# Weight sums moved from GpSimd to VectorE, later roundings, and x added to the scan result by accumulating DMAs

### What is the reference?

```python
xn = layernorm(x)                                   # x: (8, 4096, 1024) f32
g, v, d = xn @ Wg + bg, xn @ Wv + bv, xn @ Wd + bd  # 1024 x 1024 each
a = 0.001 + 0.998 * sigmoid(d)
h = linear_scan(sigmoid(g) * tanh(v), a)            # h[t] = a[t] * h[t-1] + input[t]
def wq(w): s = 1 / mean(|w|);              return clip(round(w * s), -1, 1) / s
def aq(x): s = 127 / max(|x|, axis=-1);    return clip(round(x * s), -128, 127) / s
hid = silu(aq(xn) @ wq(w_gate).T) * (aq(xn) @ wq(w_up).T)   # inner size 4096
out = x + h + aq(hid) @ wq(w_down).T
```

### What does the change do?

- Gate and up weights: VectorE no longer rounds any unit, ScalarE rounds all 32. The four weight sums of a unit (512 columns, on GpSimd) become four sums for two units (1,024 columns) on VectorE, behind the second unit's clip. The second pass over the units is spread differently over the steps.
- Hidden rows: both halves are rounded five rounds after they were made, where the first half was rounded four rounds after.
- Down slabs: the load of the next slab is issued in the round that used the last one, not in the round that needs it; the clip follows the rounding in the same round.
- x: in each round GpSimd issues a DMA that adds a 256 KB tile of x to the scan result in the scratch tensor. In the last stage only that sum is loaded, into four buffers in place of two. GpSimd's addition goes away and its scaling of output tiles goes to VectorE.
- The B loads of the last stage are ordered and gated differently.

```diff
@@ steps of the second pass over the units
-            n = (max(0, s - 5) if s < 22 else (17, 18, 19, 20)[s - 22] if s < 26 else
-                 20 + -(-(s - 25) * 24 // 21) if s < 47 else 44 if s < 50 else 44 + 2 * (s - 49) if s < 52 else
-                 min(60, s - 3))
+                 20 + -(-(s - 25) * 24 // 17) if s < 43 else 44 if s < 46 else
+                 44 + -(-(s - 45) * 12 // 14) if s < 60 else s - 3)
...
-        hy = [tile("hy0", 8), tile("hy1", 11)]
-        xy = [tile("xy0", 9), tile("xy1", 12)]
+        hy = [tile(f"hy{j}", k) for j, k in enumerate((8, 9, 11, 12))]
@@ sync queue, in round r
                 if r >= 5:
-                    store_q(r - 5, 1)
+                    store_q(r - 5, 0)
...
-                while n_down < 32 and r >= (sums[n_down - 1][0] if n_down else 3):
-                    load_down(n_down)
-                    n_down += 1
+                if r == 3:
+                    load_down(0)
+                for k, (at_round, on_act) in enumerate(sums):
+                    if at_round == r and not on_act:
+                        load_down(k + 1)
+                if 30 <= r < 61:
+                    load_down(r + 3)
+                if r >= 5:
+                    store_q(r - 5, 1)
                 if 30 <= r <= 61:
-                    load_down(r + 2)
+                    store_down(r - 30)
...
-                if 31 <= r <= 62:
-                    store_down(r - 31)
-                if r >= 4:
-                    store_q(r - 4, 0)
+                for k, (at_round, on_act) in enumerate(sums):
+                    if at_round == r and on_act:
+                        load_down(k + 1)
@@ sync queue, last stage
-                        e.wait_ge(pe_p[3], ALL + 2 * b)
-                        e.wait_ge(dve_t2, 2 * b)
+                        e.wait_ge(pe_p[4], ALL + 2 * b)
                     turn_b(b + 1, 0, 0, B11, b11_in)
+                    turn_b(b + 1, 0, 1, B12, b12_in)
...
@@ gpsimd
+            def add_x(k):
+                b, half, mp = k // 8, k // 4 % 2, k % 4
+                e.dma_start(out=d_hT[b, half, mp], in_=d_xT[b, half, mp], accum_op=OP.add, max_dma_last_dim=2048).then_inc(hx_sum, 16)
...
-            def residual(n):
-                p = n % 2
-                e.wait_ge(hy_in[p], 16 * (n // 2 + 1))
-                e.wait_ge(xy_in[p], 16 * (n // 2 + 1))
-                e.tensor_tensor(hy[p][:], hy[p][:], xy[p][:], OP.add).then_inc(pool_hx, 1)
...
             for r in range(ROUNDS):
                 if r >= 5:
-                    hidden_row(r - 5, 1)
+                    hidden_row(r - 5, 0)
                 if r:
                     hidden(r - 1, 12)
...
-                if 31 <= r <= 62:
-                    down_weight_sums(r - 31)
+                if 30 <= r <= 61:
+                    down_weight_sums(r - 30)
+                if r >= 5:
+                    hidden_row(r - 5, 1)
                 hidden(r, 11)
-                if r >= 4:
-                    hidden_row(r - 4, 0)
                 hidden(r, 22)
+                add_x(r)
...
+            e.wait_ge(hx_sum, 16 * 64)
+            for n in range(4):
+                load_residual(n)
@@ vector
+            def weight_sums(v):
+                mat, _, u, _, _, _ = plan.units[v]
+                n, c = divmod(u, 4)
+                w = W[mat][n]
+                b11, b12, b21, b22, t1, t2, t4 = (w[:, a, (c - 1) * 512:(c + 1) * 512] for a in range(7))
+                k = 4 * (plan.pair_no[(mat, u)] - 1)
+                e.wait_ge(dve_clip, plan.clip_no[v])
+                e.tensor_tensor(t1, b12, b11, OP.subtract, saturate=False).then_inc(dve_wt, 1)
...
-                if 31 <= r <= 62:
-                    down_clip(r - 31)
+                if 30 <= r <= 61:
+                    down_round(r - 30)
+                    down_clip(r - 30)
...
+            def out_scale(n):
...
+                e.tensor_tensor(y[:], y[:], half.to_broadcast([128, 2, 256]), OP.mult).then_inc(dve_bc, 1)
...
-                e.wait_ge(pool_hx, n + 1)
+                e.wait_ge(hy_in[n % 4], 16 * (n // 4 + 1))
...
-                e.tensor_tensor(y[:], y[:], hy[n % 2][:], OP.add).then_inc(dve_y, 1)
+                e.tensor_tensor(y[:], y[:], hy[n % 4][:], OP.add).then_inc(dve_y, 1)
```

More of the change, by code:

```diff
@@ L84, in put @@
         self.units.append((mat, second, u, slot, load, keep))
-    def on_vector(self, v):
-        mat, second, u, _, _, _ = self.units[v]
-        return bool(second) and u % (2 if mat == GATE else 4) == 0
     def number(self):
@@ L92, in number @@
         self.before, self.over, self.load_no = {}, {}, {}
-        self.abs_no, self.act_no, self.vec_no, self.clip_no = {}, {}, {}, {}
-        self.clip_of = {}
+        self.abs_no, self.round_no, self.clip_no = {}, {}, {}
+        self.pair_no = {}
         self.last_abs, self.keep_before = {}, {}
@@ L112, in number @@
                 self.over[v] = [last[k] for k in under if k in last]
-                into = self.vec_no if self.on_vector(v) else self.act_no
-                into[v] = len(into) + 1
+                self.round_no[v] = len(self.round_no) + 1
                 self.clip_no[v] = len(self.clip_no) + 1
-                self.clip_of[(mat, u)] = self.clip_no[v]
+                if u % 2:
+                    self.pair_no[(mat, u)] = len(self.pair_no) + 1
             last[slot] = v
@@ L334, in build_program @@
         dve_scan, dve_msum, dve_mscale = sem("dve_scan"), sem("dve_msum"), sem("dve_mscale")
-        dve_wround, dve_clip = sem("dve_wround"), sem("dve_clip")
-        pool_decay, pool_wt = sem("pool_decay"), sem("pool_wt")
+        dve_clip, dve_wt = sem("dve_clip"), sem("dve_weight_sums")
+        pool_decay = sem("pool_decay")
         dve_x, dve_xq, dve_dx, dve_xc = sem("dve_x"), sem("dve_xq"), sem("dve_dx"), sem("dve_xc")
@@ L357, in build_program @@
         act_bc = sem("act_bc")
[L358 to L361, removed]
+        hx_sum = sem("hx_sum")
+        hy_in = [sem(f"hy_in{j}") for j in range(4)]
+        dve_o21, dve_bc, dve_y = sem("dve_o21"), sem("dve_bc"), sem("dve_y")
         y_out = [[sem(f"y{k}_out{j}") for j in range(2)] for k in (11, 22, 21, 12)]
@@ L450, in load_down @@
                     e.wait_ge(dve_clip, 32)
-                elif k <= 32:
+                elif k < 33:
                     sums_done(e, k)
@@ L555, in _ @@
                     store_dp(i - 1)
-                if 31 <= r <= 62:
-                    store_down(r - 31)
-                if r >= 4:
-                    store_q(r - 4, 0)
+                if n == 2 and i < PAIRS - 2:
+                    for t in range(2):
+                        load_ffn_x(2 * i + 4 + t)
+                for k, (at_round, on_act) in enumerate(sums):
+                    if at_round == r and on_act:
+                        load_down(k + 1)
+            store_q(59, 0)
             store_q(59, 1)
@@ L564, in _ @@
             store_dp(PAIRS - 1)
-            store_q(60, 0)
             for r in range(60, 64):
+                store_q(r, 0)
                 store_q(r, 1)
-                if r < 63:
-                    store_q(r + 1, 0)
             for dd in range(16):
@@ L580, in _ @@
                     else:
-                        e.wait_ge(pe_p[3], ALL + 2 * b)
-                        e.wait_ge(dve_t2, 2 * b)
+                        e.wait_ge(pe_p[4], ALL + 2 * b)
                     turn_b(b + 1, 0, 0, B11, b11_in)
+                    turn_b(b + 1, 0, 1, B12, b12_in)
                 if dd:
+                    store_y(4 * dd - 2)
                     store_y(4 * dd - 1)
                 if ahead:
-                    turn_b(b + 1, 0, 1, B12, b12_in)
+                    if b:
+                        e.wait_ge(pe_p[3], ALL + 2 * b)
                     turn_b(b + 1, 1, 1, B22, b22_in)
@@ L607, in store_h @@
                             in_=hx[s % 3][:].rearrange("p (h c) -> p h c", h=2)).then_inc(h_out[s % 3], 16)
[L609 to L624, removed]
             def down_weight_sums(k):
@@ L653, in hidden_row, with load_residual @@
                 e.tensor_scalar(qtr[t][:], H[r % 5][:, t, :], -MAGIC, 1.0, OP.add, OP.mult).then_inc(pool_q[t], 1)
-            def load_operands(n):
+            def add_x(k):
+                b, half, mp = k // 8, k // 4 % 2, k % 4
+                e.dma_start(out=d_hT[b, half, mp], in_=d_xT[b, half, mp], accum_op=OP.add, max_dma_last_dim=2048).then_inc(hx_sum, 16)
+            def load_residual(n):
                 dd, k = divmod(n, 4)
                 b, j = divmod(dd, 2)
-                p = n % 2
[L659 to L670, removed]
+                if n >= 4:
+                    e.wait_ge(dve_y, n - 3)
+                e.dma_start(out=hy[n % 4][:], in_=d_hT[b, k % 2, j + 2 * (k in (1, 2))]).then_inc(hy_in[n % 4], 16)
             def load_scales(b):
-                e.wait_ge(dp_out, 16 * (2 * b + 2))
                 if b >= 2:
-                    e.wait_ge(pool_bc, 6 * (b - 1))
```

(93 more changed lines are left out.)

8 lines of the change are left out of this document (removed).

### Where does the old version spend its time?

The page is one execution under the profiler, slowest core; times in us unless marked ns, Lnnn a source line. Parts: engine busy times, 40 slices in busy tenths (PEclk is TensorE's granted clock), DMA queues, the critical chain, the costliest instruction groups (busy, mean ns, idle before and its releaser), DMA issues.

```text
span 2026.5 us, 30601 instructions; the slowest of 8 cores (1997.4 to 2026.5 us)
## 1 busy us (share of the span) xinstructions
PE 1623.3 (80%) x8870; PEld 888.1 (44%) x8870; DVE 1169.5 (58%) x1570; ACT 865.9 (43%) x1220; POOL 972.7 (48%) x956
## 2 busy tenths in 40 slices
PE   5898787855888898899988888898486778787884
PEld 2443333322333343333433333343275667666763
DVE  4765677788766576676787767776412322332231
ACT  4675364443556666666655556565220000000000
POOL 0221676698633343444655656565324334433444
PEclk9999988977989999999999999999798899889887
DMA  9896384436254355353534454446957897779853
GB/s 296 300 320 177 112 267 151 146 114 187 84 103 98 91 125 115 110 114 89 121 88 118 114 118 118 123 97 157 210 104 168 136 181 156 152 166 167 154 138 114
DMA packets 312547, 298.92 MB, mean 148 GB/s; under 512 B 225088, under 2 KB 258112, under 8 KB 311872
## 3 DMA queue, kind: packets, MB, share of 16 engines
q1 hardware_dynamic: 295808, 244.39, 50.1%
q0 software_dynamic: 16000, 52.44, 9.2%
q10 hardware_dynamic: 576, 0.15, 0.1%
HBM read 177.35 MB, written 74.47 MB: 124 GB/s over the span
## 4 chain that ended last, share of the span: by engine, by line
DMA 30%; PE 22%; issue 13%; POOL 12%; DVE 10%; SPq 6%; ACT 5%; DVEq 1%; POOLq 0%; ACTq 0%
PE pb L1416 15%; DMA xy<-xT 14%; DMA wds<-wdown 7%; PE pb L1499 7%; SPq L473 3%; DMA scr_wd<-comb 3%; POOL o L693 2%; DVE hx L1026 2%; ACT H L1239 2%; POOL hy L669 1%; SPq L434 1%; DMA bc<-scr_dp 1%; DMA slot<-wup 1%; POOL Wu L620 1%; DMA xnT<-tr 1%
## 5 line engine op out<-in xcount | busy, mean ns | idle before, releaser
L1416 PE MATMUL pb<-Wg,xc 128*128 128x512 fp8e4 x1792 | 484.2, 395 | 135.2 <-ACT s1g L1205 55.1
L1416 PE MATMUL pb<-Wu,xc 128*128 128x512 fp8e4 x1792 | 479.5, 392 | 3.0 <-POOL Wu L624 3.0
L1499 PE MATMUL pb<-xnT,Wa 128*128 128x512 bf16 x1536 | 360.4, 396 | 40.0 <-ACT sg L1293 36.2
L1416 PEld LDWEIGHTS pb<-Wg,xc 128*128 128x128 f16 x1792 | 175.6, 100 | 376.3 <-issue 191.4
L1462 PE MATMUL pb<-B,Wd 128*128 128x256 f16 x2048 | 251.3, 286 | 93.7 <-DVE o L981 80.8
L1416 PEld LDWEIGHTS pb<-Wu,xc 128*128 128x128 f16 x1792 | 180.3, 101 | 231.4 <-issue 33.1
L1462 PEld LDWEIGHTS pb<-B,Wd 128*128 128x128 fp8e4 x2048 | 209.1, 103 | 131.1 <-issue 97.7
L1499 PEld LDWEIGHTS pb<-xnT,Wa 128*128 128x128 bf16 x1536 | 154.0, 102 | 231.7 <-issue 73.1
L1462 PE MATMUL pb<-T,Wd 128*128 128x256 f16 x1536 | 186.6, 285 | 48.0 <-ACT o L1259 48.0
L653 POOL TENSOR_SCALAR qtr<-H 128x1024 f16<-128x1024 f32 x128 | 143.4, 1121 | 150.9 <-ACT H L1246 133.0
L684 POOL TENSOR_TENSOR hy<-hy,xy 128x512 f32<-128x512 f32 x64 | 81.5, 1274 | 279.5 <-DMA xy<-xT 279.5
(11 more groups left out here) (103 smaller groups left out, 2080.3 us busy)
## 6 DMA issues: line engine op xcount, KB each, us to landing
xin<-x SPq DMA_DIRECT2D x64, 512.0 KB, 6.3
wds<-wdown SPq DMA_DIRECT2D x64, 512.0 KB, 4.3
scr_q<-qtr SPq DMA_DIRECT2D x128, 256.0 KB, 3.9
slot<-wup SPq DMA_DIRECT2D x28, 1024.0 KB, 6.1
slot<-wgate SPq DMA_DIRECT2D x24, 1024.0 KB, 10.5
scr_hT<-hx POOLq DMA_DIRECT2D x64, 256.0 KB, 5.2
hy<-scr_hT POOLq DMA_DIRECT2D x64, 256.0 KB, 3.8
xy<-xT POOLq DMA_DIRECT2D x64, 256.0 KB, 4.2
```

The costliest lines, as they stand in the source:

```text
L1416: mm = e.matmul(pb[bank][:], xc[i % 2][:, X_SIDE[p], c * 128:(c + 1) * 128], w[:, W_SIDE[p], c * 512:(c + 1) * 512], start=(c == 0 and p i ...
L1499: mm = e.matmul(bank[:], Wa[:, t * 1024 + c * 128:t * 1024 + (c + 1) * 128], xnT[b % 2][:, c, :], start=(c == 0), stop=(c == 7))
```

### How long did it take before?

| stretch, us | PE busy | DVE busy | ACT busy | POOL busy | granted clock | DMA share |
|---|---|---|---|---|---|---|
| 0 to 200 | 164.17 | 122.33 | 117.38 | 37.56 | 0.97 | 0.89 |
| 440 to 500 | 25.73 | 54.01 | 21.68 | 53.89 | 0.72 | 0.57 |
| 600 to 800 | 177.56 | 131.66 | 129.52 | 83.39 | 0.94 | 0.51 |
| 1050 to 1400 | 305.76 | 255.33 | 209.36 | 211.61 | 0.96 | 0.47 |
| 1650 to 1750 | 74.98 | 36.03 | 5.38 | 37.98 | 0.88 | 0.76 |
| 1750 to 1850 | 84.50 | 23.80 | 7.19 | 39.83 | 0.90 | 0.77 |

### What happened to the run time?

The edit saved 6.3% of the run time.

The changed kernel takes 1903.13 us in the median, against 2029.26 us for the kernel before in the same comparison: a ratio of 0.9366, 95% interval 0.9324 to 0.9407. One execution of each kernel was 2 to 4% slower than its others (for the changed kernel with a lower granted clock on four of the cores); the ratio, and the kernel times of the experiments, leave such executions out. The profiled execution took 1894.42 us, with a span of 1892.8 us on its slowest core.

A forecast was written before the change was run, and what follows sets the result against it. It took GpSimd's x loads (last stage), GpSimd's sums and decay (scan stage) and slab waits (rounds) as limits: 2030 - 60 - 18 - 25, about 1927, plus a little for accumulating DMAs; predicted 1935 us, range 1880 to 1990.

The forecast's parts named there:

- The last stage goes by TensorE, 60 us gained: Last stage: without x loads and addition TensorE sets the pace; about 100 us idle in the whole stage, 60 us gained.
- transposing loads of B would arrive late: Last stage: some of TensorE's about 100 us idle stays, since these loads still arrive late; 60 us taken as gain.
- VectorE has room for 48 scalings: Last stage: 48 scalings of about 0.69 us, 33 us in all, fit into VectorE's 190.3 us of idle time.
- About 25 us in the rounds, and the accumulating DMAs cost a little back: Rounds: shorter slab and scale waits gain about 25 us; accumulating DMAs, with no row for their price, cost a little.
- a round more for a slab takes its wait away: Rounds: removes most of VectorE's 43.4 us wait for a down slab to land; half of it reaches TensorE.
- ScalarE's wait for the scale of hidden rows: Rounds: the later rounding of hidden rows clears this wait, within the about 25 us gained there.
- 18 us in the scan stage: Scan stage: weight sums moved to VectorE end the 31.7 us wait for GpSimd's decay; TensorE idles 15 to 20 us less.
- The price of a sum: Scan stage: 64 weight sums of 1,024 columns on VectorE at an estimated 1.2 us each, or 75 us.
- the relief: Scan stage: removes the 31.7 us the scan waits for GpSimd's decay; VectorE's scan also gains without sums beside it.
- The way to the other side: sums of 2.4 us, and accumulations that hold GpSimd ahead of the last stage: Scan stage loses 60 us, slow accumulations eat the last stage's gain: 2075 us; slower by over 2% given 0.05.

### Why was the prediction right, and where its terms failed?

The main cause of the gain is that the last stage no longer runs in a closed loop on GpSimd. In the kernel before, GpSimd issued the loads of the next tile's x and scan result only after its addition and scaling of the present one, and then waited for them: 8.0 us a tile on the average, 4.5 us of it waiting (6.8 and 3.25 us at best), where TensorE, with nothing in its way after the change, takes 6.0 us a tile. The change takes the x loads, the addition and the scaling away from GpSimd, so that it only issues loads. The last stage with its end fell from 588.9 to 461.8 us on the median core, 127 of 135 us of the whole gain; TensorE, idle for 92 us behind the first 100 us of the stage before, has no gap there after the change. With nothing but the order of two calls on GpSimd changed (loads ahead of the work on the tile, all bytes and engines as before) that stage and its end fell by 66 us, where the whole change brought 87 us in the same form of the kernels, with plain loads in place of transposing ones. In that form the part on x alone, with two buffers, GpSimd's scaling and the old order of the B loads kept, brought 108 us there, so four buffers and VectorE's scaling were not what mattered.

That fits a rule in the Trainium skill, page "DMA: Bandwidth & Descriptors", section "Rules for kernel authors": issue a DMA early, compute, and wait for it late, so that its fixed setup cost overlaps. The trace agrees: with the loads ahead, GpSimd's waits for x went from 132.7 us to 7.3 us in a window of 250 us.

Point by point:

- *The last stage goes by TensorE, 60 us gained.* Right in the mechanism, half the size: 127 us measured. The prediction put TensorE's idle time in the stage at about 100 us and left 40 of it, because transposing loads of B would arrive late. That cut is the step that failed: the idle time was 136 us and fell to 58, all of it now in the first 100 us of the stage, where it grew from 44; behind them the loads of B cost TensorE nothing. Two terms were left out as well: without gaps the granted clock behind the opening rose from 0.90 to 1.00, and the same multiplications kept TensorE busy for 399 us in place of 428; and the end behind the last product shrank from 23.7 to 5.2 us. Together that is 78, 28 and 18 us.
- *The opening of the last stage.* The prediction did not look at it. With plain loads TensorE was idle there for 40 us before, 36 us with the part on x alone and 60 us with the whole change. So some 24 us of the last stage were given back by the rest of the change; which piece of it did so was not tried.
- *VectorE has room for 48 scalings.* Right: 0.69 us each, and its combinations still wait 130.5 us for TensorE over the whole span.
- *About 25 us in the rounds, and the accumulating DMAs cost a little back.* The net is 2 us, in place of 25 less a little. With plain loads two parts cancel: on one chip the changed kernel takes 50 us less without the accumulations, with rounds 47.5 us shorter, and in the kernel before the part on x alone made the rounds 61.5 us longer. So the accumulations cost far more than a little, and the rest of the change is worth about as much. That a round more for a slab takes its wait away failed: VectorE's wait before rounding fell from 43.4 to 25.8 us, but its wait in the first pass over the slabs grew from 15.9 to 49.2. ScalarE's wait for the scale of hidden rows did go (22.4 us to none), yet TensorE's waits stayed, for VectorE's combination of products in place of ScalarE's copy (11.4 to 80.2 us, 48.3 to 20.8). The profile before had a lower bound for the price that was not used: GpSimd's queue showed 0.9 us of all 16 DMA engines for a plain 256 KB transfer (9.2% of 2026.5 us for 200 of them), or about 60 us for 64. The measured price is about 3 us each.
- *18 us in the scan stage.* 5.5 us measured, less than the cores differ among themselves (465 to 483 us after). The price of a sum was right (1.2 us expected, 1.23 to 1.38 us in the rows), and so was the relief: VectorE's scan fell from 2.02 to 1.30 us and its wait for the decay from 31.7 to 9.4 us. What was missed, by the traces alone: TensorE's turns of normed rows then wait for VectorE, 40.6 us from 200 to 470 us where it had been 18.0 us from 200 to 480. No run isolated it.
- *The way to the other side: sums of 2.4 us, and accumulations that hold GpSimd ahead of the last stage.* The sums took 1.23 to 1.38 us, so the first half did not come about. The accumulations did cost, but in the rounds and not by holding GpSimd ahead of the last stage.

The time, 1903 us against 1935 predicted, lies in the range with the right main mechanism, and partly by luck: one term was 67 us too small, and two that were 13 and 23 us too large took off half of that.

### What carries over to other kernels?

Two buffers help only if the load of the next tile goes out ahead of the work on this one; read it off an engine's own timeline, where the issue of a load stands directly before a wait for it. An addition that a DMA does in memory is not free because no engine computes it: price it by the DMA queues' share in the stage that gets it, and by what that stage waits for. A stage that does not move at all can hide two parts of a change that cancel. And a window in the middle of a stage says nothing of its opening: here the middle has no idle time left, and the first 100 us have more than before.

### What did the runs show of the hardware?

An accumulating DMA of 256 KB, from DRAM to DRAM, held the 16 DMA engines three times as long as a plain one from DRAM to SBUF. A plain copy from DRAM to DRAM was not tried, so how much of it is the addition is not shown. In the changed kernel's rounds GpSimd's queue carried only accumulations (57 issues; 540 to 1380 us); in the last stage before it carried only plain transfers of 256 KB (92 issues; 1640 to 2000 us). Queue, packets, MB, share of 16 engines, after and then before:

```profile
q0 software_dynamic: 8265, 15.06, 20.3%
```

```profile
q0 software_dynamic: 7360, 24.12, 26.7%
```

20.3% of 840 us over 57 is 3.0 us each; 26.7% of 360 us over 92 is 1.04 us each. The first queue line counts 15.06 MB: one tile's bytes for each accumulation, so the bytes do not show the price.

VectorE's scan, the same instruction, took 2019 ns on the average beside GpSimd's weight sums and 1296 ns without them. Within the kernel before, on its slowest core, the 39 scans with no such sum under way took 1293 ns on the average, the 25 with one 1859 to 2892 ns. The Trainium skill, page "GPSIMD Engine Reference", section "Specifications", says that GpSimd's interfaces to SBUF are shared with VectorE and that VectorE's instructions with two SBUF inputs, as the scan is one, or in a two-port mode contend for them; these rows agree. And the same kernel differs between chips: without accumulations it took 1834.6 us on one and 1873.2 us on another, 2% apart, so small differences are read within one chip.
